# A masked attention layer with split-precision products: VectorE order, mask step, pair buffers and the last Y banks changed

### What does this kernel compute?

```
q, k, v = heads(x @ Wq + bq), heads(x @ Wk + bk), heads(x @ Wv + bv)
scores = einsum('bhqd,bhkd->bhqk', q, k) / sqrt(32)
scores = where(adj == 0, -inf, scores)
out = einsum('bhqk,bhkd->bhqd', softmax(scores), v)
y = x + merge_heads(out) @ Wo + bo
result = (y - mean(y)) / sqrt(var(y) + 1e-5)        # over the 512 features
```

### What does the change do?

- VectorE's low part of the attention result of the first graph moves from step 1 to step 2, and the transpose of that result with it; in its step (2 or 4) it now stands behind the low part of the bank.
- VectorE makes the mask of the next group at the end of step 5, no longer at the end of step 7.
- The probability pairs have four buffers in place of two, so ScalarE waits for the transpose of the unit four back, not two back.
- At the end, TensorE does the last unit's attention ahead of the last group's first Y bank, not behind it.

```diff
-        p_pair = [sb(f"p_pair{i}", [P, 2 * HW], F16) for i in range(2)]
+        p_pair = [sb(f"p_pair{i}", [P, 2 * HW], F16) for i in range(NT)]
...
-                    if s in (1, 4) and at_least(g, 1):
+                    if s in (2, 4) and at_least(g, 1):
                         turn_attn(g - 1, s // 4)
...
             def high_part_probs(g, s):
                 act.wait_ge(exp_done, unit(g, s) + 1)
-                before, slot = back(g, s, 2)
+                before, slot = back(g, s, NT)
...
-                act.activation(p_pair[s % 2][:, 0:HW], probs[s % 2][:], ACT.Copy, scale=P_UP).then_inc(p_hi_done, 1)
+                act.activation(p_pair[s % NT][:, 0:HW], probs[s % 2][:], ACT.Copy, scale=P_UP).then_inc(p_hi_done, 1)
...
                     if exists(before):
                         low_part_probs(before, slot)
-                    if s in (1, 4) and at_least(g, 1):
-                        low_part_attn(g - 1, s // 4)
                     if s > 0 and TASKS[s - 1][0] != Y and has_next(g):
                         low_part_bank(g + 1, *TASKS[s - 1], nxt)
+                    if s in (2, 4) and at_least(g, 1):
+                        low_part_attn(g - 1, s // 4)
...
-                    if s == 7 and has_next(g):
+                    if s == 5 and has_next(g):
                         make_mask(g + 1, nxt, k + par)
...
             attend(LAST, SLOTS - 3, LAST % 2)
             attend(LAST, SLOTS - 2, LAST % 2)
+            attend(LAST, SLOTS - 1, LAST % 2)

             y_bank(LAST, 0)
-            attend(LAST, SLOTS - 1, LAST % 2)
             pe.wait_ge(y_summed, batch(LAST - 1, 1) + 1)
             y_bank(LAST, 1)
```

More of the change, by code:

```diff
@@ L257, in turn_probs @@
                 sp.sem_inc(sync_goes, 1)
-                sp.dma_start_transpose(pT[s % NT][:], p_pair[s % 2][:]).then_inc(p_turned[s % NT], 16)
+                sp.dma_start_transpose(pT[s % NT][:], p_pair[s % NT][:]).then_inc(p_turned[s % NT], 16)
             def turn_attn(g, b):
@@ L483, in low_part_probs @@
                 dve.wait_ge(p_hi_done, unit(g, s) + 1)
-                dve.scalar_tensor_tensor(out=p_pair[s % 2][:, HW:2 * HW], in0=probs[s % 2][:], scalar=P_UP,
-                                         in1=p_pair[s % 2][:, 0:HW], op0=ALU.mult,
+                dve.scalar_tensor_tensor(out=p_pair[s % NT][:, HW:2 * HW], in0=probs[s % 2][:], scalar=P_UP,
+                                         in1=p_pair[s % NT][:, 0:HW], op0=ALU.mult,
                                          op1=ALU.subtract).then_inc(p_lo_done, 1)
```

### Where does the old version spend its time?

One profiled execution on the slowest core, in us unless ns is written; L12 is line 12 of the kernel. 1 busy time (PEld: TensorE's weight loads), 2 busy tenths in 40 slices (PEclk: granted clock), 3 DMA queues, 4 the chain that ended last, 5 costly groups with the idle time before them and its releaser, 6 DMA issues.

```text
span 954.5 us, 34911 instructions
## 1 busy us (share of the span) xinstructions
PE 878.0 (92%) x11784; PEld 607.3 (64%) x11784; DVE 813.0 (85%) x3449; ACT 682.0 (71%) x1745; POOL 284.8 (30%) x386
## 2 busy tenths in 40 slices
PE   6989989999999999999999999999999999999853
PEld 4666656666666676666667666676666666666531
DVE  5778878889889988888898888898888989889882
ACT  5776767777777777777777777777777777677750
POOL 0122233333233332323333233333332333323122
PEclk9999999999999999999999999999999999999977
DMA  7387787776677776667777667776766777765772
GB/s 287 68 139 126 134 154 168 151 148 141 137 164 168 167 162 133 140 146 170 170 159 162 136 132 158 170 170 149 153 139 136 163 167 170 158 143 127 133 137 69
DMA packets 362286, 143.31 MB, mean 150 GB/s; under 512 B 340752, under 2 KB 344848, under 8 KB 361872
## 3 DMA queue, kind: packets, MB, share of 16 engines
q1 hardware_dynamic: 362256, 142.93, 70.2%
HBM read 42.21 MB, written 16.78 MB: 62 GB/s over the span
## 4 chain that ended last, share of the span: by engine, by line
DVE 42%; PE 29%; DMA 10%; issue 10%; SPq 5%; DVEq 2%; ACT 2%; POOL 0%; POOLq 0%; ACTq 0%
PE proj_ps L610 23%; DVE masked L497 11%; DVE p_pair L484 10%; DMA pT<-p_pair 9%; DVE stats L526 5%; DVE y L523 5%; PE score_ps L610 3%; PE av_ps L610 2%; DVE a_pair L463 2%; DVE v_parts L470 2%; SPq L258 2%; SPq L267 2%; DVE kT_lo L477 2%; DVE qT_lo L477 1%; ACT p_pair L422 1%
## 5 line engine op out<-in xcount | busy, mean ns | idle before, releaser
L412 ACT ACTIVATE probs<-masked,minus_max 128x128 f32<-128x128 f32 x1024 | 326.6, 391 | 166.0 <-DVE minus_max L497 165.8
L497 DVE CUSTOM_DVE_ANT_0 masked<-score_ps,mask 128x128 f32<-128x128 f32 x1024 | 236.6, 287 | 70.6 <-PE score_ps L610 52.9
L422 ACT ACTIVATE p_pair<-probs 128x512 f16<-128x512 f32 x256 | 161.3, 630 | 68.7 <-DMA pT<-p_pair 58.5
L484 DVE SCALAR_TENSOR_TENSOR p_pair<-probs,p_pair 128x512 f16<-128x512 f32 x256 | 198.5, 775 | 10.7 <-ACT p_pair L422 10.2
L610 PE MATMUL proj_ps<-wo_hi,aT 128*128 128x512 f16 x512 | 169.2, 393 | 19.9 <-DVE kT_lo L477 9.8
L230 POOL TENSOR_TENSOR xT_lo<-xT_raw,xT_hi 128x512 f16<-128x512 f32 x60 | 72.6, 1210 | 326.9 <-ACT xT_hi L375 326.9
L610 PE MATMUL proj_ps<-xT_hi,wk_hi 128*128 128x256 f16 x512 | 140.3, 274 | 21.6 <-DVE qT_lo L477 21.4
L610 PE MATMUL proj_ps<-xT_hi,wq_hi 128*128 128x256 f16 x512 | 141.1, 276 | 13.2 <-DVE wq_lo L578 8.0
L610 PE MATMUL proj_ps<-xT_lo,wq_hi 128*128 128x256 f16 x512 | 140.6, 275 | 0.0
L610 PE MATMUL proj_ps<-xT_hi,wq_lo 128*128 128x256 f16 x512 | 140.4, 274 | 0.0
L610 PE MATMUL proj_ps<-xT_hi,wk_lo 128*128 128x256 f16 x512 | 139.6, 273 | 0.0
(11 more groups left out here) (58 smaller groups left out, 1537.3 us busy)
## 6 DMA issues: line engine op xcount, KB each, us to landing
xT_raw<-x_cols SPq DMA_DIRECT2D x32, 512.0 KB, 4.3
x_in<-x_rows SPq DMA_DIRECT2D x32, 512.0 KB, 5.1
out<-y SPq DMA_DIRECT2D x64, 256.0 KB, 2.7
adj_in<-adj SPq DMA_DIRECT2D x32, 128.0 KB, 2.4
pT<-p_pair SPq DMA_TRANSPOSE x256, 3.1
w_land<-weights SPq DMA_DIRECT2D x2, 1024.0 KB, 7.6
w_land<-weights SPq DMA_DIRECT2D x4, 256.0 KB, 5.6
x_res<-weights SPq DMA_DIRECT2D x1, 1024.0 KB, 9.4
```

Source lines behind the costliest of these rows:

```text
L412: ins = act.activation(probs[s % 2][:, j * S:(j + 1) * S], masked[s % 2][:, j], ACT.Exp, bias=minus_max[s % 2][:, j:j + 1], scale=-1.0)
L422: act.activation(p_pair[s % 2][:, 0:HW], probs[s % 2][:], ACT.Copy, scale=P_UP).then_inc(p_hi_done, 1)
L484: dve.scalar_tensor_tensor(out=p_pair[s % 2][:, HW:2 * HW], in0=probs[s % 2][:], scalar=P_UP, in1=p_pair[s % 2][:, 0:HW], op0=ALU.mult, op ...
L497: ins = dve.tensor_tensor_reduce(masked[s % 2][:, j], score_ps[j][:, s % HC], mask[par][:, s // KC], -EXP_SCALE, 3.0e38, ALU.add, ALU.min, ...
```

### What were the times without the change?

| what | value |
|---|---|
| time, median of 3 runs | 959.31 us (957.75 to 959.55) |
| the profiled execution: time / span | 957.52 us / 954.5 us |
| TensorE matmuls (PE) busy | 878.0 us, 92% |
| TensorE weight loads (PEld) busy | 607.3 us, 64% |
| VectorE (DVE) busy | 813.0 us, 85% |
| ScalarE (ACT) busy | 682.0 us, 71% |
| GpSimd (POOL) busy | 284.8 us, 30% |
| granted TensorE clock, mean | 0.982 of full |
| chain that ended last | DVE 42%, PE 29%, DMA 10%, issue 10%, SPq 5% |

### Did it help?

New time over old: 0.9516, so faster.

The changed kernel takes 911.88 us (median of 4 runs, 909.44 to 914.42) against 958.53 us (957.53 to 959.55) for the kernel before, taken beside it: a ratio of 0.9516 with a 95% interval of 0.9496 to 0.9535, or 47 us less.

A forecast was written before the change was run, and what follows sets the result against it. The prediction took TensorE as busy nearly throughout the steady loop, losing time there to VectorE. From 959.3 us it took 22 us for the loop's waits and 5 us for the end: 932 us, in a range of 923 to 946.

The forecast's parts named there:

- VectorE's stretch: VectorE's steps 7, 0 and 1: moving two items out saves some 1.4 us per group, so TensorE's two waits should mostly vanish.
- The pair buffers: Four buffers free ScalarE from waiting for a transpose; given no gain, they only keep key banks' splits from becoming the limit.
- The discount: Steady loop: of 34 us of waits 22 are counted on, as part may return as other banks' waits and 0.60 us.
- The mask: VectorE: 0.84 us, from its start to the first masked maximum, goes to step 5, where VectorE is later idle 0.81 us.
- The attention result: VectorE: its low part, 0.60 us until the next instruction, now follows the bank's split, out of the stretch.
- The end: Last group: with the last transpose landed near 933, the second Y bank follows the first at about 938.4: 5 us less.
- The other side: Displaced splits delay masked maxima of steps 3 and 5, TensorE waits for scores: +10 us, 964 us; chance of slower 0.04.

### Why was the prediction right in direction and too small?

The main cause of the outcome: two things held TensorE, VectorE's order in every group and ScalarE's wait for one of only two pair buffers in many of them, and the change removed both at once. With VectorE's old order put back (the attention result's low part in step 1, the mask in step 7) the kernel took 937.19 us, with two buffers put back 933.13 us, with both put back 950.65 us, and with neither 911.88 us. A steady group (the mean of 25 groups in the middle of the kernel) went from 28.07 to 26.97 us. New order and four buffers together are 38.8 of the 47 us; the new end is the rest, about 8 us in the times and 5.9 us in the spans of the profiled executions.

- **VectorE's stretch: right in mechanism, and near in sum.** The forecast was that two items taken out of VectorE's steps 7, 0 and 1 end TensorE's waits on the low query part and on y (34 us), of which 22 us would be kept. They fell from 26.9 to 5.3 and from 7.4 to 0.9 us, and came back to 27.2 and 7.9 with the old order put back. The order was worth 17.5 us with two buffers and 25.3 us with four.
- **The pair buffers: the step that failed.** The forecast gave them "nothing of their own". They were worth 13.5 us in the old order and 21.3 us in the new one. ScalarE stood 58.5 us for transposes before, and does not stand for them at all after. ScalarE is busy for 71% of the span only, and the forecast took such a wait for free; but VectorE's low parts need what ScalarE makes next, the pair and, a little behind it in ScalarE's list, the high key part. The chain of waits before shows what follows (start us, us, what):

```profile
464.41 4.38 DMA pT<-p_pair
...
468.87 0.64 ACT p_pair L422
...
470.14 0.68 DVE a_pair L463
...
471.18 0.49 DVE kT_lo L477
...
471.79 2.76 PE proj_ps L610 x12
```

  Read down: the transpose frees the buffer, ScalarE writes the pair, VectorE does its low parts, and TensorE's Y bank starts when the low key part is out. That is a second wait of TensorE beside the one on the low query part, 10.4 us in 20 times for the low key part, and it was left out of the sum. With four buffers it is gone even in the old order (0.2 us). And with two buffers and the new order TensorE waits 16.3 us for the sums y, 0.9 us with four: there the wait for a buffer takes back part of what the order saves, so the buffers are worth more beside the new order.
- **The discount: near in size, and partly by luck.** The forecast cut 34 us to 22 because part would return as waits for other banks, and said that the buffers keep the key banks' splits from becoming the limit. With two buffers a part does return: VectorE's wait for ScalarE's high key part was 22.6 us there and 1.2 us with four, and the order was worth 17.5 us. With four buffers the order was worth 25.3 us, still not 34; by the estimate at the end of the point on the mask, what kept it there is the size of the items moved, rather than waits that returned.
- **The first groups: not in the sum.** The sum had one term for the loop and one for the end. By the ninth sum y (in the sixth of the 32 groups) the changed kernel was already 12.0 us ahead, more than five steady groups give at 1.1 us each. With four buffers and the old order that y came at 190.06 us, with two at 197.45 us: 7.4 us are the buffers'. The chain before shows the longest of ScalarE's waits for a transpose, 3.2 us, in the first groups:

```profile
62.62 7.05 DMA pT<-p_pair
...
69.75 0.64 ACT p_pair L422
...
72.60 4.45 PE proj_ps L610 x12
```

- **The mask: mis-sized.** It was priced at 0.84 us a group, from its start to the next masked maximum. But that distance holds time that stays without a mask. From the start of the normalized attention to the masked maximum of step 0 it is 0.80 us (453.73 to 454.53) and 1.05 us (481.74 to 482.79) before, and 0.43 us (432.10 to 432.53) and 0.86 us (458.77 to 459.63) after, in two groups that follow each other. The mask's own part is 0.37 and 0.19 us, 0.28 on average; over 30 groups 8 us, and putting it back alone cost 7.6 us. The attention result was priced at 0.60 us, and putting it back alone cost 14.6 us; a steady group took 27.53 us with it and 26.97 without, 0.56 us. An estimate from these: 0.60 and 0.28 us are 0.88 us a group, or 26 us over 30 groups, near the 25.3 us that the order was worth beside four buffers, where the forecast had 1.4 us a group.
- **The end: right.** 5 us were forecast; with the new end alone the span is 5.9 us shorter (954.5 to 948.6 us), and the time is 0.9917 of before (0.989 to 0.9945), or about 8 us less (5 to 11).
- **The other side: did not come.** Displaced low parts were to delay the scores of steps 3 and 5. VectorE's wait for scores fell from 52.9 to 29.8 us in all, and TensorE's wait on the masked maximum stayed at 11 us.

The Trainium skill says in "Perfetto Trace Analysis", section Optimization Strategy, that the same gap repeating on the engine that should be saturated "can mean there isn't enough SBUF/PSUM for the next tile to be allocated (buffer count, tile sizes)". This case agrees, with one difference: the repeating gap that named the buffer (58.5 us in 61 waits before the change) stood on ScalarE, at 71% busy, while the engine to be saturated, TensorE, showed only its consequence (10.4 us in 20 waits for the low key part).

### What carries over to other kernels?

When a change removes two waits, ask for each whether the other would catch the saved time. A repeated wait for a buffer on an engine with time to spare is not free if an entry behind it in that engine's list feeds the bottleneck: follow the list a few entries further. Price an instruction moved out of a stretch by what the neighbours' distance would be without it, not by the distance that it now fills.

### What did the runs show of the hardware?

In the first groups a long stall was followed by a lower granted clock, so that it cost more than its own length. Before, TensorE stood 1.92 us for the low key part and then made its Y bank of 12 matmuls, the first two at the old pace (timeline of TensorE: start us, busy us [idle before <-releaser]):

```profile
72.60 0.39 PE L610 MATMUL proj_ps<-wo_hi,aT 128*128 128x512 f16 x1 [1.92 <-DVE kT_lo L477]
...
76.88 0.46 PE L610 MATMUL av_ps<-v_parts,pT 128*128 128x33 f16 x12
```

From its start to the next product this bank took 4.28 us. After, there is no such stall, and the same bank took 2.60 us:

```profile
70.87 0.39 PE L610 MATMUL proj_ps<-wo_hi,aT 128*128 128x512 f16 x1
...
73.47 0.46 PE L610 MATMUL av_ps<-v_parts,pT 128*128 128x33 f16 x12
```

The rows by windows (busy times of PE, PEld, DVE, ACT and POOL, then the clock, the DMA share and GB/s) show the clock before: full while TensorE was busy for 2.68 of 4 us, and 0.50 of full, the lower level of 1.2 GHz, in the middle of the bank.

```profile
68.00:72.00 4.00, 2.68 (x38) 1.40 (x36) 2.06 (x9) 2.25 (x6) 0.00 (x0) 1.00 0.64 84
...
74.00:76.00 2.00, 2.00 (x7) 0.62 (x5) 1.38 (x4) 1.97 (x6) 0.00 (x0) 0.50 1.78 122
```

After, the clock is 1.00 from 64 to 80 us. So the stall and the slower bank cost 1.92 + 1.68 us, which is 3.6 of the 12.0 us that the changed kernel is ahead by the ninth y, an estimate from this one place.

The end keeps such a cost, in the changed kernel too: TensorE is busy for 1.86 of the 4 us from 886 to 890 us and 1.03 of the next 4, and from 890 to 898 us the granted clock is 0.50 of full. The 24 matmuls of the last two Y banks take 8.24 us, where 12 of them take 2.70 us in the steady loop.

```profile
886.00:890.00 4.00, 1.86 (x30) 1.12 (x27) 2.95 (x12) 2.43 (x6) 1.35 (x3) 0.99 0.34 66
890.00:894.00 4.00, 1.03 (x24) 0.82 (x24) 2.75 (x10) 0.62 (x1) 1.68 (x4) 0.50 0.88 197
894.00:898.00 4.00, 3.67 (x9) 1.35 (x10) 0.69 (x1) 0.01 (x1) 0.01 (x1) 0.50 0.52 131
```

VectorE's low part of the probabilities takes 0.69 us as a rule, but 1.03 to 1.04 us in the three places from 420 to 460 us where it began while GpSimd was in a subtraction of two operands. Timeline of VectorE and of GpSimd, after, one of the three:

```profile
426.51 1.04 DVE L484 SCALAR_TENSOR_TENSOR p_pair<-probs,p_pair 128x512 f16<-128x512 f32 x1
```

```profile
425.85 1.16 POOL L230 TENSOR_TENSOR xT_lo<-xT_raw,xT_hi 128x512 f16<-128x512 f32 x1 [7.16 <-ACT xT_hi L375]
```

The Trainium skill, "SBUF — State Buffer", section "Summary: rules for kernel authors", says that a VectorE instruction with two SBUF inputs and a GpSimd instruction that reads SBUF exclude each other, the later one waiting until the first is done. The trace fits it in part: the VectorE instruction began 0.50 us before the GpSimd one ended and was 0.35 us longer, not 0.50. No run here moved one away from the other, so the cause is not shown.
